# Inverse square roots of a decoder stack: power operations on GpSimd in place of eight polynomial steps on VectorE

## The chip, the cores and the metric

One Trainium2 chip, all 8 cores, one program. Two cores share a row of the batch: each takes a window of 384 tokens (three tiles of 128) and they exchange nothing. The metric is the device time of the slowest core, in microseconds.

## What is computed

The reference adds to x a causal attention, then a cross attention, then six decoder layers on a layer norm of x. The front of the kernel does the first two and is hardly touched here. Each of the six layers does this (16 heads of 64, model width 128, local windows of 32 tokens):

```python
def l2norm(t):
    return t / jnp.maximum(jnp.linalg.norm(t, axis=-1, keepdims=True), 1e-12)
...
q = l2norm(q) * qs
k = l2norm(k) * ksc
...
q = q * cos * scale + rotate_half(q) * sin * scale
k = k * cos * inv + rotate_half(k) * sin * inv
out = local_attention(q, k, v)
...
var = ((x - mu) ** 2).mean(-1, keepdims=True)
xn = (x - mu) / jnp.sqrt(var + 1e-05) * g + bln
a, gate = jnp.split(xn @ W1 + b1, 2, -1)
return a * jax.nn.gelu(gate, approximate=False) @ W2 + b2
```

So a layer needs, for each tile of 128 tokens, 32 inverse head norms per token (16 heads, q and k) and one inverse standard deviation per token.

## The kernel before

The stack treats 18 tiles, t = 0 to 17: three per layer, six layers. Every engine has a program of its own, a list written out by hand, and the engines meet at semaphores only. `body(step)` is the unit of each list: it holds most of the work of the layer step - 1 and, in its last part, the first tile's start of the layer `step`. An instruction that waits holds up all that stands behind it in its engine's list. "Scores part" below is the first half of a body (attention of the three tiles), "junction" the stretch where one layer's feed-forward runs beside the next layer's first projections.

What happens to a tile's q and k, by halves h (8 heads, 512 columns) and kind (0 for q, 1 for k):

- TensorE projects (`project`, L895 to L897: three products, since the weights and the input are split into a high and a low part) into a PSUM bank.
- ScalarE squares the bank into `sq` (L1147). VectorE sums the squares by head into `ssq` (`square_sum`, L1411), multiplies the bank by the cosine table into `qk_c` (`cos_part`, L1398) and by the sine table into `qk_s` (`sin_part`, L1405).
- VectorE turns the 32 sums of a tile into inverse roots `nrm` in eight steps (`root(t, n)` for n = 0 to 7, which calls `root_steps`, L150 to L166): an integer estimate and two quadratic corrections. The steps are small, 128x32, each waits for the one before, and they stand scattered between larger work in VectorE's list.
- GpSimd adds `qk_s` to `qk_c` (`rotate`, L1305) and multiplies by `nrm` (`normalise`, L1311). GpSimd can start the product only when `roots_ready` has counted the tile.
- TensorE transposes the result (L905), ScalarE copies it (L1163, L1169), TensorE makes the scores (L923, L935). VectorE takes maximum and difference (`score_max` L1441, `score_sub` L1447), ScalarE the exponential (L1174), VectorE its sum and inverse (L1453, L1458), GpSimd the product (`normalise_prob`, L1316). TensorE transposes that (L946), attends (L964) and projects out (L975).

Then the feed-forward of a tile: VectorE adds (L1465), TensorE shifts (L984, L986), VectorE makes statistics and moments `f_mv` (L1470, L1471, L1476) and the inverse deviation `f_rstd` in eight steps of 128x1 (`ffn_root`), then `f_n` (`ffn_norm`, L1490, L1492). TensorE transposes it (L992), ScalarE copies it with gain and bias (L1193), TensorE makes gate and value (L997), ScalarE the GELU (L1199), VectorE the product `f_h` (L1499), TensorE the output (L1015), VectorE the sum into `stream` (L1507). From `stream` TensorE transposes the next layer's input (L879), which ScalarE and VectorE split into `x_high` and `x_low` (L1389).

GpSimd also makes the low part of the next layer's projection weights, six pieces of 128x512 a layer (`low_part`, L267). TensorE's first projections of a layer wait for them by `w_low_ready`.

The eight steps use three more small buffers per kind of root (`root_w`, `root_u`, `root_c` and `f_w`, `f_u`, `f_c`).

Of the kernel before, what the change touches and what calls it, by code (L numbers as in the profile page):

```python
# [173 lines left out]
def decoder(nc, a, out):  # L174
    with ExitStack() as ctx:
        def sb(name, shape, dt=F32):
# [20 lines left out]
            qk_s=sb("qk_s", [P, 2, INNER]),  # L197
        )
# [71 lines left out]
def front(nc, part, ctx, a, k):  # L270
# [451 lines left out]
def stack(nc, part, a, k, out):  # L722
# [20 lines left out]
    def sems(name, n=2):  # L743
# [8 lines left out]
    root_w = sb("root_w", [P, 2, 2 * HH])  # L752
    root_u = sb("root_u", [P, 2, 2 * HH])
    root_c = sb("root_c", [P, 2, 2 * HH])
# [10 lines left out]
    f_u = sb("f_u", [P, 1])  # L765
    f_c = sb("f_c", [P, 1])
# [13 lines left out]
    root_done, roots_ready = sem("root_steps"), sem("roots_ready")  # L780
# [10 lines left out]
        sem("ffn_" + n) for n in ("x_shifted", "stats_made", "moments_ready", "root_steps", "normed"))  # L791
# [62 lines left out]
    def tensor_program(pe, front_program):  # L854
# [12 lines left out]
        def transpose_x(t):  # L867
# [4 lines left out]
            if t == 0:  # L872
                pe.wait_ge(k["s_shift_zero"], 2)
# [422 lines left out]
    def pool_program(pool):  # L1296
# [15 lines left out]

        def normalise_prob(t, h):
            pool.wait_ge(inverse_ready[h], t + 1)
            x = heads(prob[:, h, :])
            pool.tensor_tensor(x, x, bcast(pinv[:, h, :], 2, 64), ALU.mult).then_inc(prob_ready[h], 1)  # L1316

        def body(step):
            if on(step - 1):
# [4 lines left out]
                normalise_prob(t + 2, 1)  # L1324
                low_weights(t + 2, 1, 0)
# [9 lines left out]
            if on(step):  # L1335
                t = WTILES * step
                rotate(t, 0, 1)
                normalise(t, 0, 0)
                normalise(t, 0, 1)
# [5 lines left out]
                rotate(t + 1, 1, 0)  # L1345
                normalise(t + 1, 0, 1)
# [8 lines left out]
                rotate(t + 2, 1, 1)  # L1355
                normalise(t + 2, 1, 1)
# [4 lines left out]
                normalise(t + 2, 1, 0)  # L1361
                normalise_prob(t + 1, 1)
# [11 lines left out]
    def vector_program(dve, front_program):  # L1374
# [41 lines left out]

        def root(t, n):

            if n == 0:
                for h in range(2):  # L1420
                    for kind in range(2):
                        dve.wait_ge(summed[kind][h], t + 1)
                need(dve, roots_ready, t)
            else:
                dve.wait_ge(root_done, (ROOT_STEPS - 1) * t + root_input(n))
            if n == 1:
                for h in range(2):
                    for kind in range(2):
                        need(dve, normed[kind][h], t - 1)
            ins = root_steps(dve, n, flat(ssq[:, :, :]), 1e-24, ALU.max, flat(root_w[:, :, :]), flat(root_u[:, :, :]),  # L1430
                             flat(root_c[:, :, :]), flat(nrm[:, t % 2, :, :]))
            ins.then_inc(roots_ready if n == ROOT_STEPS - 1 else root_done, 1)
# [80 lines left out]
        def body(step):  # L1513
            if on(step - 2):
                t = WTILES * (step - 2)
                ffn_root(t + 2, 2)
            if on(step - 1):
# [284 lines left out]
```

## Time and profile before

| what | value |
| --- | --- |
| time, median of 3 runs | 447.34 us (447.19 to 447.48) |
| span of the profiled execution, slowest core (core 6) | 446.6 us |
| spans of the eight cores | 442.5 to 446.6 us |
| what the median of the runs stands above this span | 0.74 us |
| busy: PE, DVE, ACT, POOL | 364.0, 372.7, 268.0, 268.5 us |
| instructions: DVE, POOL | 982, 248 |
| five full layers, from square sum to square sum | 60.76, 60.19, 60.22, 60.69, 60.20 us |
| mean granted TensorE clock of the core | 0.973 |

No time of its own is recorded for the profiled execution apart from its span, so the span is compared with the median of the runs. Engines: PE is TensorE's products, PEld its weight loads, DVE is VectorE, ACT is ScalarE, POOL is GpSimd, SP the queue that issues most DMAs. A row of the timeline gives the start in us from the span's start, the duration in us, the engine, the line, the operation, the tiles by the program's names with sizes, a count if several were merged, and in brackets how long the engine stood idle before and what released it. Neighbouring instructions of one engine overlap a little, as one is read in while the other drains. A busy time is an average over stages with other limits, so the timelines of one layer are what to read.

### The profile page before, as it was taken

Reading aid. Unit: us, or ns where it says so; the run is one execution under the profiler, and the core shown is the slowest. Engines: PE = TensorE matmul, PEld = TensorE weight load, DVE = VectorE, ACT = ScalarE, POOL = GpSimd, SP = SyncE. Lnnn points to the kernel's source line nnn. Section 1 sums busy time; section 2 is a strip of 40 time slices with the busy share of each in tenths; the row PEclk is TensorE's granted clock in tenths of the full one; section 3 lists DMA queues with packets and bytes.
Section 4 is the critical chain, followed back from the end, with each engine's and each line's share of the span. In section 5 each row is a group of like instructions: output and inputs, shape, how many; then the busy total and the mean of one; then the engine's idle time right before and its main releaser. Section 6 shows DMA issues by size and latency. Waiting matters only on the chain.

```text
span 446.6 us, 13673 instructions; the slowest of 8 cores (442.5 to 446.6 us)
## 1 busy us (share of the span) xinstructions
PE 364.0 (81%) x5292; PEld 290.6 (65%) x5292; DVE 372.7 (83%) x982; ACT 268.0 (60%) x524; POOL 268.5 (60%) x248
## 2 busy tenths in 40 slices
PE   5745889877898897899878988789898789887893
PEld 2623566566777676777667766667776678666783
DVE  2584778999789998799997899986999978999753
ACT  1441455465873776756768657677477676674751
POOL 1394233778646686746886466766479773678400
PEclk9795999999999999999999999999999999999996
DMA  8930000520004420005500055100254000120000
GB/s 188 214 146 1 0 1 2 183 71 23 1 3 139 152 81 4 1 10 198 165 4 1 3 178 167 27 4 2 55 178 139 3 3 1 37 77 23 1 10 12
DMA packets 8505, 28.00 MB, mean 63 GB/s; under 512 B 1323, under 2 KB 2296, under 8 KB 6904
## 3 DMA queue, kind: packets, MB, share of 16 engines
q1 hardware_dynamic: 8208, 26.28, 19.3%
q10 hardware_dynamic: 232, 0.83, 0.8%
q8 instruction: 43, 0.70, 0.7%
q14 instruction: 22, 0.18, 0.1%
HBM read 18.26 MB, written 0.20 MB: 41 GB/s over the span
## 4 chain that ended last, share of the span: by engine, by line
DVE 46%; PE 23%; issue 15%; ACT 7%; POOL 5%; DMA 2%; DVEq 1%; POOLq 0%; ACTq 0%
DVE ssq L1411 7%; DVE qk_c L1398 6%; POOL qk_c L1311 4%; PE banks L997 4%; DVE qk_s L1405 4%; PE banks L964 3%; PE banks L975 3%; DVE f_h L1499 2%; DVE nrm L155 2%; DVE root_u L161 2%; DVE prob L1447 2%; ACT prob L1174 2%; PE banks L905 2%; DMA front_x<-in_x 2%; DVE f_c L159 1%
## 5 line engine op out<-in xcount | busy, mean ns | idle before, releaser
L1305 POOL TENSOR_TENSOR qk_c<-qk_c,qk_s 128x512 f32<-128x512 f32 x72 | 91.9, 1283 | 59.2 <-DVE qk_s L1405 59.2
L1311 POOL TENSOR_TENSOR qk_c<-qk_c,nrm 128x512 f32<-128x512 f32 x72 | 74.0, 1045 | 26.9 <-DVE nrm L166 26.4
L905 PE MATMUL banks<-const,qk_c 128*128 128x128 f32 x288 | 43.8, 278 | 17.7 <-POOL qk_c L1311 15.6
L895 PE MATMUL banks<-w_high,x_high 128*128 128x512 f32 x108 | 47.9, 444 | 8.3 <-DVE x_low L1389 4.9
L1147 ACT ACTIVATE sq<-banks 128x512 f32<-128x512 f32 x72 | 41.5, 597 | 21.1 <-PE banks L897 20.3
L1316 POOL TENSOR_TENSOR prob<-prob,pinv 128x512 f32<-128x512 f32 x36 | 37.6, 1045 | 25.4 <-DVE pinv L1458 25.2
L1398 DVE TENSOR_TENSOR qk_c<-banks,rot 128x512 f32<-128x512 f32 x72 | 48.5, 681 | 5.2 <-ACT sq L1147 5.0
L905 PEld LDWEIGHTS banks<-const,qk_c 128*128 128x128 f32 x288 | 32.1, 141 | 26.8 <-issue 20.6
L1405 DVE TENSOR_TENSOR qk_s<-banks,rot 128x512 f32<-128x512 f32 x72 | 48.3, 677 | 0.0
L1411 DVE TENSOR_REDUCE ssq<-sq 128x8 f32<-128x512 f32 x72 | 46.2, 675 | 0.0
L267 POOL TENSOR_TENSOR w_low<-w_raw,w_high 128x512 fp32r<-128x512 f32 x36 | 44.8, 1267 | 0.0
L896 PE MATMUL banks<-w_low,x_high 128*128 128x512 f32 x108 | 42.6, 394 | 0.0
L897 PE MATMUL banks<-w_high,x_low 128*128 128x512 f32 x108 | 42.5, 393 | 0.0
L964 PE MATMUL banks<-pbd,v_back 128*64 128x64 f32 x576 | 37.3, 228 | 1.1 <-ACT pbd L1182 1.1
L1453 DVE TENSOR_REDUCE psum<-prob 128x8 f32<-128x512 f32 x36 | 24.5, 681 | 16.4 <-ACT prob L1174 16.4
L975 PE MATMUL banks<-weights,attT 128*128 128x128 f32 x288 | 36.5, 276 | 0.7
L964 PE MATMUL banks<-pbd,v_own 128*64 128x64 f32 x576 | 36.0, 222 | 0.2 <-issue 0.2
L975 PEld LDWEIGHTS banks<-weights,attT 128*128 128x128 f32 x288 | 34.4, 191 | 1.8 <-issue 1.3
L964 PEld LDWEIGHTS banks<-pbd,v_back 128*64 128x64 f32 x576 | 30.1, 137 | 6.8 <-issue 3.6
L1169 ACT COPY kT<-banks 128x512 f32<-128x512 f32 x36 | 21.0, 585 | 20.8 <-PE banks L905 20.7
L1174 ACT ACTIVATE prob<-prob 128x512 f32<-128x512 f32 x36 | 22.8, 633 | 13.9 <-DVE prob L1447 13.8
L935 PE MATMUL banks<-kT,qT 64*32 64x64 f32 x2304 | 31.0, 224 | 0.0
(163 smaller groups left out, 871.8 us busy)
## 6 DMA issues: line engine op xcount, KB each, us to landing
w_raw<-in_weights SPq DMA_DIRECT2D x6, 1536.0 KB, 6.6
v_back<-v_own SPq DMA_DIRECT2D x36, 192.0 KB, 2.9
weights<-in_weights SPq DMA_DIRECT2D x6, 1049.0 KB, 7.0
v_back<-v_own SPq DMA_DIRECT2D x24, 64.0 KB, 2.6
front_only<-in_front_consts ACTq DMA_DIRECT2D x1, 772.5 KB, 7.7
front_packed<-in_front_weights SPq DMA_DIRECT2D x1, 487.0 KB, 9.5
front_x<-in_x SPq DMA_DIRECT2D x1, 256.0 KB, 7.5
const<-in_consts SPq DMA_DIRECT2D x1, 192.0 KB, 7.8
```

The source lines that it names most:

```text
L267: pool.tensor_tensor(k["w_low"][:, cols], k["w_raw"][:, cols], k["w_high"][:, cols].bitcast(F32), ALU.subtract).then_inc(k["w_low_ready"][ ...
L895: pe.matmul(bank[b][:, :], x_high[:, tok], w_high[:, cols], start=True, stop=False)
L896: pe.matmul(bank[b][:, :], x_high[:, tok], w_low[:, cols], start=False, stop=False)
L897: pe.matmul(bank[b][:, :], x_low[:, tok], w_high[:, cols], start=False, stop=True).then_inc(projected[kind][h], 1)
L905: last = pe.transpose(bank[b][:, P * c:P * c + P], qk_c[:, t % 2, kind, P * pair:P * pair + P], ident)
L964: last = pe.matmul(dst[64 * hp:64 * hp + 64, :, wpar, :], v, pbd[:, h, 2 * hp + c // 2, :, q0:q0 + WIN], start=True, stop=True)
L975: last = pe.matmul(bank[OUT_BANK][:, 0:D], attT[:, c, :], W(t, "wo")[:, D * c:D * c + D], start=(c == 0), stop=(c == PAIRS - 1))
L1305: pool.tensor_tensor(x, x, qk_s[:, kind, cols], ALU.add).then_inc(rotated[kind][h], 1)
L1311: pool.tensor_tensor(x, x, bcast(nrm[:, t % 2, h, HH * kind:HH * kind + HH], 2, DH), ALU.mult).then_inc(normed[kind][h], 1)
L1398: dve.tensor_tensor(heads(qk_c[:, t % 2, kind, HALF * h:HALF * h + HALF]), heads(bank[PROJ_BANK[h][kind]][:, :]), bcast(table(t, 2 * kind) ...
L1405: dve.tensor_tensor(dst[:, :, ::-1, :], b, bcast(table(t, 2 * kind + 1).rearrange("p (r d) -> p r d", r=2), 1, HH), ALU.mult).then_inc(tur ...
L1411: dve.tensor_reduce(ssq[:, h, HH * kind:HH * kind + HH], heads(sq[:, h, kind, :]), AX.X, ALU.add).then_inc(summed[kind][h], 1)
```

## The change

The four functions that did the roots on VectorE go, and two on GpSimd come. `inverse_norms(t)` waits for the four square sums of the tile, clamps all 32 into `root_w` and raises them to the power -0.5 in one `tensor_tensor` against a constant `minus_half`. `ffn_inverse(t)` adds the epsilon to the variance and does the same for one column. A semaphore `clamped` frees `ssq`, one count per tile, and `square_sum` now waits for it. `root_w` has two slots. The front's own layer norms keep the eight steps.

```diff
+        pool.memset(k["minus_half"][:, :], -0.5).then_inc(k["s_shift_zero"], 1)
...
+        def inverse_norms(t):
+            for h in range(2):
+                for kind in range(2):
+                    pool.wait_ge(summed[kind][h], t + 1)
+            n = t % 2
+            pool.tensor_scalar(root_w[:, n, :], ssq[:, :, :].rearrange("p h n -> p (h n)"), 1e-24, None,
+                               ALU.max).then_inc(clamped, 1)
+            pool.wait_ge(clamped, t + 1)
+            if t == 0:
+                pool.wait_ge(k["s_shift_zero"], 3)
+            pool.tensor_tensor(nrm[:, n, :, :].rearrange("p h n -> p (h n)"), root_w[:, n, :],
+                               k["minus_half"][:, 0:1].broadcast_to([P, 4 * HH]), ALU.pow).then_inc(roots_ready, 1)
+
+        def ffn_inverse(t):
+            pool.wait_ge(f_moments, t + 1)
+            pool.tensor_scalar(f_w[:, :], f_mv[:, 1:2], LN_EPS, 1.0, ALU.add, ALU.mult).then_inc(f_root, 1)
+            pool.wait_ge(f_root, 2 * t + 1)
+            need(pool, f_normed, t)
+            pool.tensor_tensor(f_rstd[:, :], f_w[:, :], k["minus_half"][:, :], ALU.pow).then_inc(f_root, 1)
...
                 normalise_prob(t + 2, 1)
+                ffn_inverse(t + 1)
                 low_weights(t + 2, 1, 0)
...
                 rotate(t, 0, 1)
+                inverse_norms(t)
                 normalise(t, 0, 0)
+            if on(step - 1):
+                t = WTILES * (step - 1)
+                ffn_inverse(t + 2)
...
                 rotate(t + 1, 1, 0)
+                inverse_norms(t + 1)
                 normalise(t + 1, 0, 1)
...
                 rotate(t + 2, 1, 1)
+                inverse_norms(t + 2)
                 normalise(t + 2, 1, 1)
...
                 normalise(t + 2, 1, 0)
+                ffn_inverse(t)
                 normalise_prob(t + 1, 1)
...
             dve.wait_ge(squared[kind][h], t + 1)
+            need(dve, clamped, t)
             dve.tensor_reduce(ssq[:, h, HH * kind:HH * kind + HH], heads(sq[:, h, kind, :]), AX.X,
                               ALU.add).then_inc(summed[kind][h], 1)
...
         def ffn_norm(t):
-            dve.wait_ge(f_root, ROOT_STEPS * (t + 1))
+            dve.wait_ge(f_root, 2 * t + 2)
```

In VectorE's list the calls of `root` and `ffn_root` are left out and nothing else moves; the lists of TensorE, ScalarE and SP keep their order. Line numbers of the changed kernel are other than before: L1303 is `rotate`, L1309 `normalise`, L1316 and L1321 the clamp and the power of the norms, L1326 and L1329 the add and the power of the feed-forward, L268 `low_part`, L1334 `normalise_prob`, L1417 `low_x`, L1426 `cos_part`, L1433 `sin_part`, L1440 `square_sum`, L1493 and L1495 `ffn_norm`.

VectorE, scores part, from the second sum of squares of tile t+1 to the second sine product, before (here `x_low` is `low_x(t+2)`, `smax` and `prob` are the first half's scores of tile t):

```order
L1411 TENSOR_REDUCE ssq<-sq 128x8 x2
L1405 TENSOR_TENSOR qk_s<-banks,rot 128x8x2x32
L153 TENSOR_SCALAR root_w<-ssq 128x32
L1389 TENSOR_TENSOR x_low<-banks,x_high 64x128 x2
L155 TENSOR_SCALAR nrm<-root_w 128x32
L1441 TENSOR_REDUCE smax<-banks 128x8
L157 TENSOR_TENSOR root_u<-root_w,nrm 128x32
L1447 TENSOR_TENSOR prob<-banks,smax 128x512
L159 TENSOR_TENSOR root_c<-root_u,nrm 128x32
L1405 TENSOR_TENSOR qk_s<-banks,rot 128x8x2x32
```

and the same place with the change:

```order
L1440 TENSOR_REDUCE ssq<-sq 128x8 x2
L1433 TENSOR_TENSOR qk_s<-banks,rot 128x8x2x32
L1417 TENSOR_TENSOR x_low<-banks,x_high 64x128 x2
L1453 TENSOR_REDUCE smax<-banks 128x8
L1459 TENSOR_TENSOR prob<-banks,smax 128x512
L1433 TENSOR_TENSOR qk_s<-banks,rot 128x8x2x32
```

Four of the tile's eight steps stood ahead of the second sine product; none does now.

GpSimd, junction, from the last probability product of a layer to the first head products of the next, before:

```order
L1316 TENSOR_TENSOR prob<-prob,pinv 128x512
L267 TENSOR_TENSOR w_low<-w_raw,w_high 128x512 x3
L1305 TENSOR_TENSOR qk_c<-qk_c,qk_s 128x512 x2
L267 TENSOR_TENSOR w_low<-w_raw,w_high 128x512
L1305 TENSOR_TENSOR qk_c<-qk_c,qk_s 128x512
L1311 TENSOR_TENSOR qk_c<-qk_c,nrm 128x512 x2
```

and with the change:

```order
L1334 TENSOR_TENSOR prob<-prob,pinv 128x512
L1326 TENSOR_SCALAR f_w<-f_mv 128x1
L1329 TENSOR_TENSOR f_rstd<-f_w,minus_half 128x1
L268 TENSOR_TENSOR w_low<-w_raw,w_high 128x512 x3
L1303 TENSOR_TENSOR qk_c<-qk_c,qk_s 128x512 x2
L268 TENSOR_TENSOR w_low<-w_raw,w_high 128x512
L1303 TENSOR_TENSOR qk_c<-qk_c,qk_s 128x512
L1316 TENSOR_SCALAR root_w<-ssq 128x32
L1321 TENSOR_TENSOR nrm<-root_w,minus_half 128x32
L1309 TENSOR_TENSOR qk_c<-qk_c,nrm 128x512
L1326 TENSOR_SCALAR f_w<-f_mv 128x1
L1329 TENSOR_TENSOR f_rstd<-f_w,minus_half 128x1
```

The second tile's feed-forward inverse now stands ahead of three weight pieces, and the third tile's behind the first head product of the next layer.

## Rows read from the trace of the kernel before

**Rows 1.** Busy by stretch: length, PE, PEld, DVE, ACT, POOL, granted clock, DMA share, GB/s.
```profile
268.30:328.99 60.69, 51.70 (x834) 42.62 (x832) 54.72 (x145) 41.20 (x81) 40.86 (x37) 1.00 0.22 69
```

**Rows 2.** Groups of instructions: root steps, exponential (count, busy us, mean ns, idle before).
```profile
L1174 ACT ACTIVATE prob<-prob 128x512 f32<-128x512 f32 x36 | 22.8, 633 | 13.9 <-DVE prob L1447 13.8
...
L155 DVE TENSOR_SCALAR nrm<-root_w 128x32 int32<-128x32 int32 x18 | 15.1, 841 | 0.2
...
L159 DVE TENSOR_TENSOR f_c<-f_u,f_rstd 128x1 f32<-128x1 f32 x18 | 12.4, 691 | 0.2
...
L166 DVE SCALAR_TENSOR_TENSOR nrm<-root_w,nrm 128x32 f32<-128x32 f32 x18 | 3.4, 188 | 0.2
```

**Rows 3.** Timeline (start us, us, instruction), VectorE, scores part of the layer.
```profile
270.70 0.77 DVE L155 TENSOR_SCALAR nrm<-root_w 128x32 int32<-128x32 int32 x1
...
272.93 0.68 DVE L1405 TENSOR_TENSOR qk_s<-banks,rot 128x512 f32<-128x512 f32 x1
...
286.18 1.26 DVE L161 SCALAR_TENSOR_TENSOR root_u<-root_c 128x32 f32<-128x32 f32 x1
```

**Rows 4.** Timeline, GpSimd, scores part of the layer.
```profile
273.69 1.29 POOL L1305 TENSOR_TENSOR qk_c<-qk_c,qk_s 128x512 f32<-128x512 f32 x1 [2.27 <-DVE qk_s L1405]
275.40 2.04 POOL L1311 TENSOR_TENSOR qk_c<-qk_c,nrm 128x512 f32<-128x512 f32 x2 [0.42 <-DVE nrm L166]
...
286.12 1.27 POOL L1305 TENSOR_TENSOR qk_c<-qk_c,qk_s 128x512 f32<-128x512 f32 x1 [0.95 <-DVE qk_s L1405]
288.86 3.05 POOL L1311 TENSOR_TENSOR qk_c<-qk_c,nrm 128x512 f32<-128x512 f32 x3 [1.47 <-DVE nrm L166]
...
292.86 1.28 POOL L1305 TENSOR_TENSOR qk_c<-qk_c,qk_s 128x512 f32<-128x512 f32 x1
294.22 1.04 POOL L1311 TENSOR_TENSOR qk_c<-qk_c,nrm 128x512 f32<-128x512 f32 x1
```

**Rows 5.** Timeline, TensorE, scores part of the layer.
```profile
276.59 0.63 PE L905 MATMUL banks<-const,qk_c 128*128 128x128 f32 x4 [1.38 <-POOL qk_c L1311]
...
289.49 0.47 PE L923 MATMUL banks<-mask_r,ident_r 128*128 128x256 f32 x2 [1.94 <-DVE prob L1447]
...
295.40 0.63 PE L905 MATMUL banks<-const,qk_c 128*128 128x128 f32 x4 [0.70 <-POOL qk_c L1311]
...
300.01 0.30 PE L992 MATMUL banks<-const,f_n 128*128 128x128 f32 x1 [0.79 <-DVE f_n L1492]
```

**Rows 6.** Timeline, GpSimd, junction of two layers.
```profile
304.58 3.72 POOL L267 TENSOR_TENSOR w_low<-w_raw,w_high 128x512 fp32r<-128x512 f32 x3
...
318.98 1.29 POOL L1305 TENSOR_TENSOR qk_c<-qk_c,qk_s 128x512 f32<-128x512 f32 x1 [0.91 <-DVE qk_s L1405]
323.28 2.04 POOL L1311 TENSOR_TENSOR qk_c<-qk_c,nrm 128x512 f32<-128x512 f32 x2 [3.01 <-DVE nrm L166]
```

**Rows 7.** Timeline, TensorE, junction of two layers.
```profile
309.51 0.48 PE L895 MATMUL banks<-w_high,x_high 128*128 128x512 f32 x1 [0.68 <-issue]
...
321.03 0.47 PE L895 MATMUL banks<-w_high,x_high 128*128 128x512 f32 x1 [0.83 <-DVE x_low L1389]
...
323.91 0.30 PE L992 MATMUL banks<-const,f_n 128*128 128x128 f32 x1 [0.56 <-DVE f_n L1492]
```

**Rows 8.** Timeline, VectorE, junction of two layers.
```profile
305.99 0.21 DVE L1476 BATCH_NORM_AGGREGATE f_mv<-f_st 128x2 f32<-128x12 f32 x1
...
317.60 0.51 DVE L153 TENSOR_SCALAR root_w<-ssq 128x32 f32<-128x32 f32 x1
...
319.09 1.22 DVE L155 TENSOR_SCALAR nrm<-root_w 128x32 int32<-128x32 int32 x1
```

**Rows 9.** Timeline, GpSimd, a one-column fill before the front.
```profile
1.84 0.10 POOL L387 MEMSET front_vx<- 77x1 f32 x1
```

**Rows 10.** Timeline, VectorE, last tile: first and last of eight steps.
```profile
435.90 0.15 DVE L153 TENSOR_SCALAR f_w<-f_mv 128x1 f32<-128x1 f32 x1
...
437.05 0.16 DVE L166 SCALAR_TENSOR_TENSOR f_rstd<-f_w,f_rstd 128x1 f32<-128x1 f32 x1
```

More of the change, by code:

```diff
@@ L751, in stack @@
     nrm = sb("nrm", [P, 2, 2, 2 * HH])
-    root_w = sb("root_w", [P, 2, 2 * HH])
-    root_u = sb("root_u", [P, 2, 2 * HH])
-    root_c = sb("root_c", [P, 2, 2 * HH])
+    root_w = sb("root_w", [P, 2, 4 * HH])
     smax = sb("smax", [P, 2, HH])
@@ L790, in stack @@
     f_shifted, f_stats, f_moments, f_root, f_normed = (
-        sem("ffn_" + n) for n in ("x_shifted", "stats_made", "moments_ready", "root_steps", "normed"))
+        sem("ffn_" + n) for n in ("x_shifted", "stats_made", "moments_ready", "inverse_deviation_steps", "normed"))
     fT_made, fT_ready, gate_made, gate_ready, value_made, hidden_ready, f_out_made, f_added = (
@@ L1337, in body @@
                 rotate(t, 0, 1)
+                inverse_norms(t)
                 normalise(t, 0, 0)
+            if on(step - 1):
+                t = WTILES * (step - 1)
+                ffn_inverse(t + 2)
+            if on(step):
+                t = WTILES * step
                 normalise(t, 0, 1)
@@ L1415, in flat @@
             return ap.rearrange("p h n -> p (h n)")
[L1417 to L1432, printed above, removed]
         def half_scores():
@@ L1513, in body @@
         def body(step):
[L1514 to L1517, printed above, removed]
-                t = WTILES * (step - 1)
-                root(t, 3)
-            if on(step - 2):
-                t = WTILES * (step - 2)
-                ffn_root(t + 2, 3)
-            if on(step - 1):
-                t = WTILES * (step - 1)
-                root(t, 4)
-            if on(step - 2):
-                t = WTILES * (step - 2)
-                ffn_root(t + 2, 4)
-            if on(step - 1):
-                t = WTILES * (step - 1)
-                root(t, 5)
-            if on(step - 2):
-                t = WTILES * (step - 2)
-                ffn_root(t + 2, 5)
             if on(step - 1):
@@ L1537, in body @@
                 cos_part(t, 1, 1)
-            if on(step - 2):
-                t = WTILES * (step - 2)
-                ffn_root(t + 2, 6)
-            if on(step - 1):
-                t = WTILES * (step - 1)
-                root(t, 6)
-            if on(step - 2):
-                t = WTILES * (step - 2)
-                ffn_root(t + 2, 7)
-            if on(step - 1):
-                t = WTILES * (step - 1)
-                root(t, 7)
             if on(step - 2):
@@ L1680, in body @@
                 add_attention(t + 2)
-            if on(step):
-                t = WTILES * step
-                root(t, 0)
             if on(step - 1):
@@ L1692, in body @@
                 ffn_statistics(t + 2)
-            if on(step):
-                t = WTILES * step
-                root(t, 1)
             if on(step - 1):
@@ L1703, in body @@
                 t = WTILES * (step - 1)
-                ffn_root(t + 2, 0)
-            if on(step):
-                t = WTILES * step
-                root(t, 2)
-            if on(step - 1):
-                t = WTILES * (step - 1)
-                ffn_root(t + 2, 1)
         front_program(dve, lambda: low_x(0))
```

47 lines of the change are left out of this document (3 added, 44 removed).

## The prediction

> **What bounds the kernel now.** I read the busy time by stretch first, then the groups of instructions, then the three timelines of one layer, 268.30 to 328.99 us of the profiled execution; the five full layers repeat within 0.6 us. In that layer VectorE is busy for 54.72 of 60.69 us, TensorE for 51.70, GpSimd for 40.86 [rows 1]. TensorE's granted clock is 1.00 there, the 2.4 GHz level, so no term comes from it. TensorE therefore stands still for about 9.0 us a layer, and the reader is to see what ends its larger stops. Three stand in the scores part: 1.38 us for GpSimd's head product, 1.94 us for VectorE's score difference, 0.79 us for the feed-forward norm f_n [rows 5]. Three stand where two layers meet: 0.68, 0.83 and 0.56 us [rows 7]. No single engine is the bound; it is a loop VectorE to GpSimd to TensorE, and the root steps sit in it twice. They fill VectorE's queue, and GpSimd waits for their last (1.47 and 3.01 us [rows 4, 6]).
>
> **What is removed.** VectorE loses 288 instructions: sixteen steps for each of 18 tiles. The eight groups of head-norm steps run from 15.1 us busy (841 ns each) down to 3.3 us and add up to 54.0 us; the eight of the feed-forward, from 12.4 us (691 ns each) down to 2.7 us, add up to 35.2 us [rows 2]. That is 89.2 us, 5.0 us a tile, a fifth of the span. The means are so far apart because a step that works on SBUF alone ends with a running GpSimd product: root_u starts at 286.18 and takes 1.26 us, to 287.44, while the GpSimd sum that began at 286.12 takes 1.27 us, to 287.39 [rows 3, 4]; the same step takes 0.188 us where nothing is in its way [rows 2]. So the stops vanish with the steps.
>
> **What is added.** GpSimd gets, per tile, a clamp and a power of 32 columns for the norms, and an add and a power of one column for the feed-forward. Each depends on the one before. Clamp: 0.10 us fixed, as a one-column fill [rows 9], plus 32/512 of a product's 1.02 us [rows 4] makes 0.17, say 0.18. From an end to the start of a dependent instruction on GpSimd takes 0.08 us (the sum from 292.86 lasts 1.28 us, the product follows at 294.22 [rows 4]). No row shows a power. Low end: it costs a product's rate, 0.17 us. High end: it costs GpSimd what the eight steps cost VectorE, times 1.5, the ratio of the 1.02 us product [rows 4] to VectorE's 0.68 us on the same 512 columns [rows 3]: 8 x 0.188 x 1.5 = 2.3 us. I take the middle, **1.2 us**, because it does more work per element than a product but pays the fixed part once. One column: between 0.10 us and 8 x 0.15 x 1.5 = 1.8 us [rows 10]; I take 0.30, near the fill, since the fixed part rules there. So one norm inverse holds GpSimd for 0.18 + 0.08 + 1.2 + 0.08 = 1.54 us, one feed-forward inverse for 0.12 + 0.08 + 0.30 + 0.08 = 0.58 us.
>
> The Trainium skill, "GPSIMD Engine Reference", section on performance pitfalls for Q7 kernels, says that a chain of dependent fp32 operations costs 4 cycles an element for each link. Eight links on 32 elements at the page's 1.2 GHz would make 0.85 us, an estimate, so about 1.0 us with a fixed part, and the total would come out some 3.6 us lower than mine. No run here shows it yet.
>
> **Scores part, six times.** Ahead of the second sine product of tile t+1 four root steps go; by its place in the queue it ends 1.2 us earlier, of which the stopped step at 270.70 is 0.77 us [rows 3]. GpSimd's sum, which waited for it, starts at 272.5 instead of 273.69, ends at 273.75, and the inverse follows to 275.3, against 275.40: 0.1 us won [rows 4]. TensorE's 1.38 us stop stays. From there GpSimd runs without a pause. The sum at 286.12 no longer waits 0.95 us for VectorE: it starts at 285.1, ends at 286.35, and with 1.54 us the products start at 287.9 against 288.86: 0.96 us won [rows 4]. Meanwhile VectorE, rid of eight more steps, has the score difference ready near 285 instead of 289.3, and TensorE's 1.94 us stop goes: scores(t+1,1) start at 287.5 [rows 5]. The next bound is GpSimd's queue: the products from 287.9 and what follows to the product at 294.22 end 1.0 us earlier, so TensorE's transposes at 295.40 start at 294.4 [rows 4, 5]. The feed-forward inverse comes next and is ready at 294.84, while f_n stands in VectorE's queue behind the sum of the third tile's exponentials. That sum needs three ScalarE instructions of some 0.6 us, the exponential (0.633 us [rows 2]) last, after the transposes end at 295.0, and 0.6 us of its own, so it ends at about 297.65 and covers the inverse by 2.8 us. The probability product behind the inverse starts at 294.84 against 295.2, and TensorE's queue covers it by some 0.15 us only. f_n ends at 298.3, its transpose starts at 298.4 against 300.01 [rows 5]. **Gain 1.6 us, 6 times: 9.6 us.**
>
> **Junction, five times.** GpSimd takes the feed-forward inverse of tile t+1 ahead of three weight pieces (3.72 us [rows 6]). The moments, made by VectorE, end at 306.20 [rows 8]. Shifted by 1.6 this is 304.6; the product ahead of the pieces ends at 304.6 - 1.6 = 303.0, so GpSimd waits 1.6 us, and the second weight piece ends at 304.7 + 0.58 + 2 x 1.24 = 307.8. TensorE's projection wants it at 309.51 - 1.6 = 307.9 [rows 7]: nothing gained, nothing lost. At 319.09 the 1.22 us step [rows 8] no longer holds up x_low, so TensorE's 0.83 us stop goes. The step at 317.60 [rows 8] goes too, 0.4 us in the queue, so the sine product behind it, and with it GpSimd's sum of 318.98 [rows 6], comes 2.0 us earlier, at 317.0. But GpSimd now has in one row that sum (to 318.25), the norm inverse (319.8), a product (320.8) and the feed-forward inverse (321.4), and f_n on VectorE waits for the last, with all of VectorE's queue behind it. f_n ends at 322.15 and its transpose starts at 322.3 against 323.91 [rows 7]: again 1.6 us, so the 0.8 is given back in a new stop of 1.4 us. **Gain 0.**
>
> **Edges.** Tile 0 has no step before it to share the queue with; GpSimd waits there for the roots too, and I put the gain at 0.6 us. In the last tile the eight steps run alone, from 435.90 to 437.21 = 1.31 us [rows 10]; 0.1 + 0.58 replaces them: 0.6, and 0.2 for the tile before, 0.8 us.
>
> Sum: 9.6 + 0 + 0.6 + 0.8 = 11.0 us. The span of 446.6 becomes 435.6; the median of the runs stands 0.74 us above this span, so **436.3 us**. The price of the 32-column power is on the path in every tile (two of three in the scores part, one at the junction): 18 us per us of it. Zero gain is at 1.2 + 11.0 / 18 = 1.8 us.
>
> **Rivals.** (1) **A cheap power**, 0.5 us: 18 x 0.7 = 12.6 us more, 424 us. For it: it is one instruction, and TensorE's 9.0 us of stops a layer leave room. [...] (2) **GpSimd's queue takes the place of VectorE's**, slower: at the 2.3 us end the head products start 1.1 us later each time, and 18 x 1.1 - 11.0 = +8.8 us, 456 us. It decides from 1.8 us upward. For it: GpSimd takes 1.5 times VectorE's time on the same work [rows 3, 4], and has no pause between 275.40 and 296. The Trainium skill, "GPSIMD Engine Reference", section on engine selection, speaks for this rival: two-input elementwise work is about twice slower there than on VectorE. (3) **Eight separate passes** inside the power, each with a fixed part of 0.10 and 0.08 us: 2.3 + 8 x 0.18 = 3.7 us, 18 x 2.5 - 11.0 = +34 us, 481 us. (4) **It comes to nothing**: the price falls on the break-even, or VectorE's relief is hidden behind the exponentials of ScalarE as it is behind the transposes at 276.59; 447 us.
>
> **Chances.** Forecast (power 0.85 to 1.7 us) 0.36; cheap 0.19; GpSimd's queue 0.23; eight passes or worse 0.16; nothing 0.06. Faster by over 0.2% (what a measurement of this kernel can tell from no change) 0.55, same 0.06, slower 0.39. The forecast's own range is 429 to 446. The whole range goes from 424, the cheap case, to 480, which takes in the 2.3 us end and the ground up to the eight passes; outside it about 0.05 below and 0.14 above.
>
> **What would show it.** Right: the 128x32 power at 0.9 to 1.7 us, the one-column one near 0.3; VectorE's busy time near 285 us; the 1.94 us stop gone, the 1.38 us stop still there; a new stop of VectorE ahead of f_n at the junction, released by GpSimd. Wrong: a power above 1.8 us with every head product late; or GpSimd waiting as long for the square sums as it now does for the roots; or weight pieces that TensorE waits for at the junction.

## The result: 539.4 us in place of 447.3, and the profile after

| | before | changed kernel |
| --- | --- | --- |
| median of 4 runs | 447.32 us (447.19 to 447.48) | 539.4 us (538.15 to 540.23) |
| ratio | 1 | 1.2044 [1.2018, 1.2071] |
| spans of the eight cores | 442.5 to 446.6 us | 531.8 to 536.4 us |
| granted clock of the profiled core | 0.973 | 0.874 (all eight: 0.874 to 0.880) |
| instructions of VectorE, GpSimd | 982, 248 | 694, 321 |

The change made the kernel slower by 92 us, a fifth. The forecast of 436.3 us and its range up to 480 were both missed. In some runs of the experiments one or more cores show a lower granted clock than the rest; those cores are left out where spans are compared, and "the undisturbed cores" below means the others.

The page of the changed kernel, parts 1 and 4 (busy time of each engine, and the chain of work that ended last by engine and line):

```profile
span 536.4 us, 13495 instructions; the slowest of 8 cores (531.8 to 536.4 us)
...
PE 389.2 (73%) x5292; PEld 320.1 (60%) x5292; DVE 311.4 (58%) x694; ACT 268.0 (50%) x524; POOL 385.5 (72%) x321
...
POOL 45%; issue 20%; PE 16%; DVE 12%; ACT 4%; DMA 1%; POOLq 0%; DVEq 0%; ACTq 0%
```

GpSimd rose from 268.5 to 385.5 us and now makes up 45% of the chain. TensorE does the same 5292 products and yet is busy for 25 us longer: that is its clock, below. The groups of what the change added (count, busy us, mean ns, idle before), and of the first half of f_n:

```profile
L1321 POOL TENSOR_TENSOR nrm<-root_w,minus_half 128x32 f32<-128x32 f32 x18 | 98.3, 5459 | 1.5
L1329 POOL TENSOR_TENSOR f_rstd<-f_w,minus_half 128x1 f32<-128x1 f32 x18 | 10.0, 555 | 1.5
L1316 POOL TENSOR_SCALAR root_w<-ssq 128x32 f32<-128x32 f32 x18 | 5.3, 293 | 0.9
L1326 POOL TENSOR_SCALAR f_w<-f_mv 128x1 f32<-128x1 f32 x18 | 3.5, 192 | 18.9 <-DVE f_mv L1488 18.0
L1493 DVE TENSOR_SCALAR f_n<-mid,f_mv,f_rstd 128x64 f32<-128x64 f32 x18 | 11.5, 636 | 38.9 <-POOL f_rstd L1329 38.7
```

**The power of 32 columns takes 5.46 us, not 1.2.** All 18 of them lie on the chain that ended last, 98.3 us or 18% of the span. The timeline of one layer, GpSimd, shows where they stand in the queue (it answers to [rows 4, 6]):

```profile
303.96 5.46 POOL L1321 TENSOR_TENSOR nrm<-root_w,minus_half 128x32 f32<-128x32 f32 x1
309.56 1.04 POOL L1309 TENSOR_TENSOR qk_c<-qk_c,nrm 128x512 f32<-128x512 f32 x1
310.69 0.19 POOL L1326 TENSOR_SCALAR f_w<-f_mv 128x1 f32<-128x1 f32 x1
310.96 0.54 POOL L1329 TENSOR_TENSOR f_rstd<-f_w,minus_half 128x1 f32<-128x1 f32 x1
311.46 1.04 POOL L1309 TENSOR_TENSOR qk_c<-qk_c,nrm 128x512 f32<-128x512 f32 x1
...
326.81 5.46 POOL L1321 TENSOR_TENSOR nrm<-root_w,minus_half 128x32 f32<-128x32 f32 x1
332.42 2.04 POOL L1309 TENSOR_TENSOR qk_c<-qk_c,nrm 128x512 f32<-128x512 f32 x2
...
344.22 5.45 POOL L1321 TENSOR_TENSOR nrm<-root_w,minus_half 128x32 f32<-128x32 f32 x1
349.81 3.04 POOL L1309 TENSOR_TENSOR qk_c<-qk_c,nrm 128x512 f32<-128x512 f32 x3
...
367.77 3.75 POOL L268 TENSOR_TENSOR w_low<-w_raw,w_high 128x512 fp32r<-128x512 f32 x3
```

And TensorE's stops in the same layer (it answers to [rows 5, 7]):

```profile
312.96 0.45 PE L990 MATMUL banks<-const,f_n 128*128 128x128 f32 x1 [7.17 <-DVE f_n L1495]
...
333.60 1.09 PE L903 MATMUL banks<-const,qk_c 128*128 128x128 f32 x4 [6.64 <-POOL qk_c L1309]
...
352.00 0.63 PE L903 MATMUL banks<-const,qk_c 128*128 128x128 f32 x4 [3.60 <-POOL qk_c L1309]
...
370.42 0.47 PE L893 MATMUL banks<-w_high,x_high 128*128 128x512 f32 x1 [1.03 <-POOL w_low L268]
```

There is one long stop for each power. Two wait for the head product behind it; the longest, 7.17 us, waits for f_n. VectorE stands for 7.55 us ahead of f_n, for a feed-forward inverse that itself takes 0.8 us but has the power and a head product in front of it in GpSimd's queue (the rows from 303.96 to 310.96). The 1.94 us stop for the score difference [rows 5] is gone.

Busy by stretch, the same layer from one clamp to the next, and two stretches that begin where a power ends, so that the last 3.5 and 1.3 us of TensorE's stop lie in them (the columns are those of [rows 1]):

```profile
303.58:381.00 77.42, 57.21 (x833) 48.72 (x833) 44.75 (x97) 41.38 (x81) 60.24 (x48) 0.85 0.17 55
309.42:316.00 6.58, 3.04 (x12) 2.79 (x13) 4.31 (x7) 1.05 (x2) 4.70 (x6) 0.50 0.13 54
...
332.30:338.00 5.70, 4.40 (x15) 3.74 (x16) 2.12 (x5) 1.70 (x3) 5.58 (x6) 0.50 0.00 0
```

A layer went from 60.69 [rows 1] to 77.42 us. TensorE's idle time in it went from 9.0 to 20.2 us, and its busy time from 51.70 to 57.21 for as many products: after standing still for some 7 us it is granted 0.50, the 1.2 GHz level, where it had 1.00 in the whole layer before. Five layers, from first power to first power (81.37 to 457.32), take 375.95 us against 302.06 before, 73.9 of the 89.8 us by which the span grew; the rest lies outside them, in the sixth layer with its three powers and at the edges. Behind the stop of 3.60 us, too, the clock falls, but later: the first four transposes still take 0.63 us, and from 353.00 to 356.50 the granted clock is 0.51.

### The profile page after: what moved, and what is told of

It is laid out like the page before. It is cut to its first block, busy times and chain, and to the rows that moved or that the text cites. A ratio compares the mean times of both kernels' runs of the same rounds, so it can differ in the third digit from the quotient of the medians.

```text
span 536.4 us, 13495 instructions; the slowest of 8 cores (531.8 to 536.4 us)
## 1 busy us (share of the span) xinstructions
PE 389.2 (73%) x5292; PEld 320.1 (60%) x5292; DVE 311.4 (58%) x694; ACT 268.0 (50%) x524; POOL 385.5 (72%) x321
## 4 chain that ended last, share of the span: by engine, by line
POOL 45%; issue 20%; PE 16%; DVE 12%; ACT 4%; DMA 1%; POOLq 0%; DVEq 0%; ACTq 0%
POOL nrm L1321 18%; POOL qk_c L1303 8%; POOL qk_c L1309 5%; POOL w_low L268 5%; POOL prob L1334 4%; PE banks L903 4%; DVE ssq L1440 2%; PE banks L995 2%; DMA front_x<-in_x 1%; DVE qk_s L1433 1%; POOL f_rstd L1329 1%; PE banks L893 1%; ACT prob L1172 1%; POOL root_w L1316 1%; DVE qk_c L1426 1%
## 5 line engine op out<-in xcount | busy, mean ns | idle before, releaser
L1303 POOL TENSOR_TENSOR qk_c<-qk_c,qk_s 128x512 f32<-128x512 f32 x72 | 91.6, 1280 | 54.0 <-DVE qk_s L1433 53.8
L903 PE MATMUL banks<-const,qk_c 128*128 128x128 f32 x288 | 57.4, 342 | 67.6 <-POOL qk_c L1309 66.6
L1321 POOL TENSOR_TENSOR nrm<-root_w,minus_half 128x32 f32<-128x32 f32 x18 | 98.3, 5459 | 1.5
L903 PEld LDWEIGHTS banks<-const,qk_c 128*128 128x128 f32 x288 | 42.4, 175 | 78.3 <-issue 73.1
L1309 POOL TENSOR_TENSOR qk_c<-qk_c,nrm 128x512 f32<-128x512 f32 x72 | 74.1, 1044 | 3.0
L893 PE MATMUL banks<-w_high,x_high 128*128 128x512 f32 x108 | 54.9, 508 | 5.6 <-POOL w_low L268 5.1
L1426 DVE TENSOR_TENSOR qk_c<-banks,rot 128x512 f32<-128x512 f32 x72 | 48.6, 682 | 8.7 <-ACT sq L1145 8.5
L1440 DVE TENSOR_REDUCE ssq<-sq 128x8 f32<-128x512 f32 x72 | 47.0, 676 | 10.9 <-ACT sq L1145 10.7
L1334 POOL TENSOR_TENSOR prob<-prob,pinv 128x512 f32<-128x512 f32 x36 | 37.6, 1046 | 17.0 <-DVE pinv L1470 16.8
L1433 DVE TENSOR_TENSOR qk_s<-banks,rot 128x512 f32<-128x512 f32 x72 | 48.1, 675 | 0.0
L894 PE MATMUL banks<-w_low,x_high 128*128 128x512 f32 x108 | 47.7, 442 | 0.0
L895 PE MATMUL banks<-w_high,x_low 128*128 128x512 f32 x108 | 47.2, 437 | 0.0
L268 POOL TENSOR_TENSOR w_low<-w_raw,w_high 128x512 fp32r<-128x512 f32 x36 | 45.0, 1274 | 0.0
L1161 ACT COPY qT<-banks 128x512 f32<-128x512 f32 x36 | 21.2, 588 | 46.9 <-PE banks L903 46.2
L990 PE MATMUL banks<-const,f_n 128*128 128x128 f32 x18 | 6.0, 334 | 40.6 <-DVE f_n L1495 40.5
```

Of the source, the lines that this page charges most:

```text
L268: pool.tensor_tensor(k["w_low"][:, cols], k["w_raw"][:, cols], k["w_high"][:, cols].bitcast(F32), ALU.subtract).then_inc(k["w_low_ready"][ ...
L893: pe.matmul(bank[b][:, :], x_high[:, tok], w_high[:, cols], start=True, stop=False)
L903: last = pe.transpose(bank[b][:, P * c:P * c + P], qk_c[:, t % 2, kind, P * pair:P * pair + P], ident)
L1303: pool.tensor_tensor(x, x, qk_s[:, kind, cols], ALU.add).then_inc(rotated[kind][h], 1)
L1309: pool.tensor_tensor(x, x, bcast(nrm[:, t % 2, h, HH * kind:HH * kind + HH], 2, DH), ALU.mult).then_inc(normed[kind][h], 1)
L1321: pool.tensor_tensor(nrm[:, n, :, :].rearrange("p h n -> p (h n)"), root_w[:, n, :], k["minus_half"][:, 0:1].broadcast_to([P, 4 * HH]), AL ...
```

## The experiments

Theory A was that the price of the power makes the slowdown, and that each us of it is on the path in every tile. Its rivals were B, that the new places in GpSimd's queue and the new waits cost as much, whatever the instruction; C, that the feed-forward inverse does it; and D, that part of it is TensorE's clock. After e3 one more was formed, E: that one inverse's place at the junction has a price of its own. A ratio is that to the kernel before, with its 95% interval; the timelines of an experiment are those of one undisturbed core. Line numbers in an experiment can be a few other than in the changed kernel.

### e1_mult and e8_mult_again: the power replaced by a product

```diff
-                               k["minus_half"][:, 0:1].broadcast_to([P, 4 * HH]), ALU.pow).then_inc(roots_ready, 1)
+                               k["minus_half"][:, 0:1].broadcast_to([P, 4 * HH]), ALU.mult).then_inc(roots_ready, 1)
```

The inverse roots of the head norms are left out; the feed-forward's stay. All instructions, waits and queues are the changed kernel's.

> The changed kernel with the power over the 32 norm columns made a product over the same columns; it leaves out the inverse roots of the head norms, all waits and places stay. Theory A (the price of the 128x32 power, 5.46 us, on the path of each of the 18 tiles): about 18 x 5.2 = 94 us less than the changed kernel's 539.4, so 445 us or less, and by the sum of the prediction at a price of 0.2 us, with the measured 0.85 us feed-forward inverse, about 425 us. Theory B (the new places in GpSimd's queue and the new waits are what costs, whatever the instruction): still 480 us or more. TensorE's granted clock: back near 0.97 if it fell only because of the long stops.

> e1_mult again (the norm power made a product, leaves out the inverse roots of the head norms), since its only undisturbed timing had one run. Theory A and the sum of the prediction at this price: 427 to 433 us, ratio about 0.965. If the ratio is above 0.99, the structure of the change gains nothing.

```profile
L1321 POOL TENSOR_TENSOR nrm<-root_w,minus_half 128x32 f32<-128x32 f32 x18 | 4.3, 241 | 1.5
```

Measured in e1: median 440.1 us; lowest run 432.74 us; the undisturbed cores span 425.6 to 432.5 us. In e8: 435.3 us (lowest 432.7), ratio 0.9688 [0.9623, 0.9753], clock about 0.97, some 2 us above what was expected. Theory B, which asked for 480 us or more, falls. One operation code, 5.22 us dearer 18 times (94 us), makes the whole step from below 447 to 539 us: with a cheap operation in its place the change is faster than the kernel before. The spans differ by some 105 us (about 429 against 531.8 to 536.4), 11 more than was put in. Busy by stretch for one layer of e1, between two of its products in the power's place:

```profile
245.97:304.12 58.15, 50.79 (x833) 42.50 (x832) 44.45 (x97) 40.87 (x81) 44.58 (x49) 1.00 0.23 73
```

TensorE's 833 products take 50.79 us at a clock of 1.00 here, and 57.21 us at 0.85 in the changed kernel.

### e2_pow8 and e12_pow4: a part of the columns raised to the power

```diff
+            pool.tensor_tensor(y[:, 0:8], root_w[:, n, 0:8],
+                               k["minus_half"][:, 0:1].broadcast_to([P, 8]), ALU.pow)
+            pool.tensor_tensor(y[:, 8:4 * HH], root_w[:, n, 8:4 * HH],
+                               k["minus_half"][:, 0:1].broadcast_to([P, 4 * HH - 8]), ALU.mult).then_inc(roots_ready, 1)
```

The other 24 columns (28 in e12, where 4 stands for 8) get a product, so their roots are left out.

> As e1_mult, but 8 of the 32 columns are a true power and the other 24 a product in a second instruction; it leaves out the inverse roots of those 24. From 0.56 us for one column and 5.46 us for 32 the power costs 0.158 us a column, so 8 columns 1.67 us and both instructions some 1.95 us. Theory A with 18 us per us of price: e1_mult + 18 x 1.7 = about 30 us above e1_mult, near 455 us, close to the kernel before. Theory B: no difference from e1_mult beyond the time of one small instruction, under 8 us. A slope well under 18 would say that part of the price is covered.

> As e2_pow8 with 4 of the 32 columns a true power (the inverse roots of the other 28 left out): price 0.56 + 3 x 0.158 = 1.03 us for the power and 0.23 us for the product, 1.26 us together, the price the prediction took. Theory A, linear between e1_mult (0.24 us, 433) and the changed kernel (5.46 us, 539), 20 us per us: 454 us. If the first microsecond were covered, as no row of before excludes, it would stay near 433 to 440.

Groups in e2:

```profile
L1322 POOL TENSOR_TENSOR nrm<-root_w,minus_half 128x8 f32<-128x8 f32 x18 | 30.2, 1678 | 1.5
...
L1324 POOL TENSOR_TENSOR nrm<-root_w,minus_half 128x24 f32<-128x24 f32 x18 | 4.1, 225 | 0.0
```

and in e12:

```profile
L1322 POOL TENSOR_TENSOR nrm<-root_w,minus_half 128x4 f32<-128x4 f32 x18 | 18.8, 1046 | 1.5
...
L1324 POOL TENSOR_TENSOR nrm<-root_w,minus_half 128x28 f32<-128x28 f32 x18 | 4.2, 232 | 0.0
```

e2: 470.4 us, ratio 1.044 [1.0358, 1.0521], clock 0.931 to 0.938. That is 15 us above the 455 that theory A expected: e1 had come out 8 us above the 425 taken for it, and e2 stands 38 us above e1 where 30 were expected. e12: median 460.82 us, lowest run 454.79 us; theory A expected 454, and the first microsecond is not covered. The power goes by columns: 0.555, 1.046, 1.678 and 5.459 us for 1, 4, 8 and 32 of them lie on a line of 0.40 us + 0.158 us a column within 0.02 us. The spans of undisturbed cores against the price of the two instructions:

| kernel | power and product, us | span, undisturbed cores, us |
| --- | --- | --- |
| e1, e8 | 0.24 | 425.6 to 432.6 |
| e12 | 1.28 | 445.9 to 454.4 |
| e2 | 1.90 | 463.5 to 468.7 |
| changed kernel | 5.46 | 531.8 to 536.4 |

With the middles 429, 450, 466.5 and 534 the slope over the whole is (534 - 429) / (5.46 - 0.24) = 20.1 us per us, about 20 in the first step and 19 in the last; between e12 and e2 it comes out steeper, some 27, on a difference of 0.62 us only. Against the 18 of the prediction that is one instruction on the path in every tile, and a little besides.

### e3_ffn_only and e4_norms_only: one of the two moves alone

The diff for e3 gives the norms their eight steps on VectorE back, as before, and takes `inverse_norms` off GpSimd's list; e4 does the same with the feed-forward's. The edit of GpSimd's list for e3:

```diff
                 rotate(t, 0, 1)
-                inverse_norms(t)
                 normalise(t, 0, 0)
...
                 rotate(t + 1, 1, 0)
-                inverse_norms(t + 1)
...
                 rotate(t + 2, 1, 1)
-                inverse_norms(t + 2)
```

and for e4:

```diff
                 normalise_prob(t + 2, 1)
-                ffn_inverse(t + 1)
                 low_weights(t + 2, 1, 0)
...
-            if on(step - 1):
-                t = WTILES * (step - 1)
-                ffn_inverse(t + 2)
...
                 normalise(t + 2, 1, 0)
-                ffn_inverse(t)
                 normalise_prob(t + 1, 1)
```

> The kernel before with only the feed-forward inverse on GpSimd (add and one-column power, in the changed kernel's places); the head norms keep their eight steps on VectorE. Theory A: 0.19 + 0.56 us and two handovers replace 35.2 us of VectorE's work; where GpSimd's queue delays it it costs up to 0.9 us, so 438 to 450 us. Theory C (the changed kernel's stop of VectorE ahead of f_n, 38.7 us in all for the feed-forward power, is the feed-forward inverse's own doing): 470 us or more.

> The kernel before with only the head norms' inverse on GpSimd; the feed-forward keeps its eight steps on VectorE. Theory A: close to the changed kernel, 525 to 545 us. Theory C: 500 us or less.

e3: 463.86 us (lowest 461.18), ratio 1.025 [1.014, 1.036], undisturbed cores about 456.5 us. e4: 518.01 us (lowest 515.58), ratio 1.1469 [1.1388, 1.155], spans 508.8 to 515.8 us. e3 missed what theory A expected (438 to 450), and stayed below theory C's 470: there is no long power in it, and it is slower than before. TensorE at a junction of e3:

```profile
268.00 0.30 PE L994 MATMUL banks<-const,f_n 128*128 128x128 f32 x1 [2.90 <-DVE f_n L1510]
```

GpSimd, the next junction:

```profile
326.53 1.04 POOL L1313 TENSOR_TENSOR qk_c<-qk_c,nrm 128x512 f32<-128x512 f32 x1 [2.58 <-DVE nrm L166]
327.65 0.19 POOL L1319 TENSOR_SCALAR f_w<-f_mv 128x1 f32<-128x1 f32 x1
327.93 0.55 POOL L1322 TENSOR_TENSOR f_rstd<-f_w,minus_half 128x1 f32<-128x1 f32 x1
```

The feed-forward inverse of the third tile stands behind a head product that still waits 2.58 us for VectorE's roots, so f_n is late by that and by the product: a stop of 2.90 us where [rows 7] has 0.56. A short instruction behind a waiting one costs what the one ahead waits for. In e4 (between what theory A and its rival expected) that place is free, and the stop ahead of f_n is 0.31 us again, but the stops for the head products stay at 2.01, 6.51 and 3.87 us. So with the long power in the queue, some 21 of the 92 us (539.4 - 518.0) hang on the move of the feed-forward, which has no dear instruction itself.

### e6_ffn_first: the changed kernel with the order at the junction turned

```diff
                 rotate(t, 0, 1)
-                inverse_norms(t)
-                normalise(t, 0, 0)
             if on(step - 1):
                 t = WTILES * (step - 1)
                 ffn_inverse(t + 2)
             if on(step):
                 t = WTILES * step
+                inverse_norms(t)
+                normalise(t, 0, 0)
```

> The changed kernel with one thing moved: at the junction GpSimd makes the third tile's feed-forward inverse ahead of the norm inverse and the first head product instead of behind them. Theory E (the queue behind the long power is what the moved feed-forward inverse pays: VectorE's stop ahead of f_n of 7.6 us, five times): the stop goes to under 2 us, VectorE's work behind it comes earlier, and the time falls by 10 to 25 us, to 515 to 530. Theory A alone: the head product is still late by the same power, so the gain is under 5 us.

520.93 us (lowest 520.47), ratio 1.1608 [1.1577, 1.164]: 18.5 us less than the changed kernel. GpSimd at the junction:

```profile
297.30 0.55 POOL L1329 TENSOR_TENSOR f_rstd<-f_w,minus_half 128x1 f32<-128x1 f32 x1
297.93 0.33 POOL L1316 TENSOR_SCALAR root_w<-ssq 128x32 f32<-128x32 f32 x1
298.35 5.46 POOL L1321 TENSOR_TENSOR nrm<-root_w,minus_half 128x32 f32<-128x32 f32 x1
```

The wait of VectorE ahead of f_n falls from 7.6 to 1.0 us at most, and the stop of 7.17 us becomes one of 3.60 us for the head products, 3.6 us a junction, five times 18. This is nearly all of the 21 us that e4 put on the move of the feed-forward, and bears theory E out. It isn't a cost beside that of the power: e1 has the inverse in the same place, behind a product of 0.24 us, and its stop ahead of f_n is 1.98 us.

### e7_ffn_only_first, e10_piece_first, e11_ffn_only_first_again: the cheap half, in the right place

e7 and e11 are e3 with e6's order (the feed-forward inverse ahead of the first head product; the norms' steps stay on VectorE). e10 also puts one weight piece ahead of the other junction inverse:

```diff
                 normalise_prob(t + 2, 1)
-                ffn_inverse(t + 1)
                 low_weights(t + 2, 1, 0)
+                ffn_inverse(t + 1)
                 low_weights(t + 2, 0, 0)
```

> The kernel with only the feed-forward inverse on GpSimd, and at the junction the third tile's inverse ahead of the first head product instead of behind it. Theory E: e3_ffn_only was about 10 us slower than before because f_n came 2.5 us later at each of five junctions; without that it is level with before or a little faster, ratio 0.99 to 1.00. Rival: the 0.56 us power and its handovers cost by themselves at the other two tiles; then it stays 1% or more slower.

> e7_ffn_only_first with GpSimd's next weight piece ahead of the second tile's feed-forward inverse, in the 1.65 us in which GpSimd waits for the moments. TensorE's stop of 1.02 us for a weight piece at each junction should shrink to the 0.7 us that x_low leaves, or less: 1.5 to 5 us faster than e7_ffn_only_first, 436 to 440 us. If GpSimd's queue was no bound there: the same as e7.

> e7_ffn_only_first again beside e10 and with more rounds: ratio 0.980 to 0.990 to the kernel before.

e7: 444.07 us (lowest 440.51), ratio 0.9847 [0.9797, 0.9896]. e11, the same kernel on another chip: 443.6 us (lowest 439.34), 0.9843 [0.9782, 0.9903]. e10: 442.03 us (lowest 441.45), 0.9819 [0.977, 0.9868]. They are **faster than both kernels**, by 1.5 to 1.8% of the kernel before, a little more than theory E had given e7 (0.99 to 1.00). From e3 to e7 the order alone is worth 19.8 us. TensorE in e7, at a junction:

```profile
304.73 0.47 PE L897 MATMUL banks<-w_high,x_high 128*128 128x512 f32 x1 [1.02 <-POOL w_low L268]
...
316.24 0.47 PE L897 MATMUL banks<-w_high,x_high 128*128 128x512 f32 x1 [0.81 <-DVE x_low L1407]
```

and GpSimd ahead of the first of them:

```profile
301.29 0.19 POOL L1319 TENSOR_SCALAR f_w<-f_mv 128x1 f32<-128x1 f32 x1 [1.65 <-DVE f_mv L1494]
301.57 0.55 POOL L1322 TENSOR_TENSOR f_rstd<-f_w,minus_half 128x1 f32<-128x1 f32 x1
302.08 3.75 POOL L268 TENSOR_TENSOR w_low<-w_raw,w_high 128x512 fp32r<-128x512 f32 x3
```

GpSimd stands 1.65 us for the moments with the weight pieces queued behind, and TensorE then waits 1.02 us for the second piece. With one piece ahead of the inverse (e10) the wait for w_low leaves TensorE's list of waits, and undisturbed cores span 431.8 to 436.7 us against 435.3 to 439.0 of e11 on the same chip: about 2 us by their means, in the direction expected, which the two ratios, with intervals that overlap, don't tell apart. The 442.03 us are above the 436 to 440 expected.

### e5_warm and e9_warm_short: does the clock cost anything?

Products of 128x384 on constants, whose result is overwritten, fill TensorE's three long stops; nothing else differs from the changed kernel. In e5 they were 18, 9 and 19, in e9 8, 4 and 9:

```diff
             bank_turn(b, (qT_ready, kT_ready)[kind][h], t + 1)
+            for _ in range({(1, 0, 1): 8, (2, 0, 0): 4}.get((t % WTILES, h, kind), 0)):
+                pe.matmul(bank[b][:, 0:C_COLS], ident, const[:, :], start=True, stop=True)
...
             bank_turn(FT_BANK, fT_ready, t + 1)
+            for _ in range(9 if t % WTILES == 2 and t + 1 < TILES else 0):
+                pe.matmul(bank[FT_BANK][:, 0:C_COLS], ident, const[:, :], start=True, stop=True)
```

> The changed kernel, with idle products on TensorE in its three long stops of a layer (18 ahead of the transposes of tile t+1's first half of k, 9 ahead of those of tile t+2's first half of q, 19 ahead of the transpose of the third tile's f_n; each 0.33 us at the full clock, results overwritten by the transposes). They are meant to end before what TensorE waits for arrives. Theory A alone (the 5.46 us power on the path): no change, 539 us. Theory D (of the 92 us some 20 are the granted clock, which falls to 0.50 after a stop, 1.2 GHz, and makes the products behind it slower): the mean granted clock rises from 0.876 to above 0.95 and the time falls by 10 to 25 us, to 515 to 530.

> e5_warm's idle products take two passes each, so its 18, 9 and 19 lasted 11.8, 6.0 and 12.4 us instead of 6.0, 3.0 and 6.3 and held TensorE up. Here 8, 4 and 9, that is 5.3, 2.7 and 5.9 us, inside the stops of 6.6, 3.6 and 7.2 us. Theory D (some 20 of the 92 us are the granted clock): clock above 0.95 and 515 to 530 us. Theory A alone: 539 us, as changed.

e5 misfired: 575.6 us, ratio 1.282 [1.2784, 1.2857]. It held the clock at 0.977, but each of its products is recorded as two passes of 0.33 us, twice what I had counted, so the filling outlasted the stop that it should fill:

```profile
321.02 12.42 PE L992 MATMUL banks<-const 128*128 128x384 f32 x38
```

e9 stays inside the stops: 530.45 us, ratio 1.1795 [1.1724, 1.1867], undisturbed cores 520.6 to 527.3 us at clock 0.95 to 0.97. The timeline of TensorE, and then the busy times in a stretch of 5.70 us from the end of the same stop on:

```profile
317.41 5.32 PE L901 MATMUL banks<-const 128*128 128x384 f32 x16
...
324.11 0.66 PE L905 MATMUL banks<-const,qk_c 128*128 128x128 f32 x4 [1.38 <-POOL qk_c L1313]
```

Busy by stretch:

```profile
324.11:329.81 5.70, 5.58 (x94) 4.65 (x95) 3.85 (x8) 4.31 (x8) 5.70 (x6) 1.00 0.17 45
```

The head product comes as late as before, so the stop is the same 6.7 us, 5.3 of them filled. But what follows it runs at 1.00, and four transposes take 0.66 us where they took 1.09. The time falls by 9 us by the medians, by 11 if the two ratios are applied to 447.3 us, half of the 20 that theory D had put on the clock, and ends at the edge of its 515 to 530 us. So about 10 of the 92 us are TensorE's clock, brought on by the stops; the other 80, by subtraction, go with the stops themselves. The 10 us may be a little low: the four products put into the third stop leave 2.88 us of it open, and eight transposes behind it still take 1.81 us, where they took 1.90.

## Why the prediction was wrong

**The step that failed is the price of the power.** "I take the middle, 1.2 us": it measured 5.46 us. Even the high end, 2.3 us, and the 3.7 us of rival (3) were below it, so the range could not hold: the price lies past rival (3), and the time past the top of the range, where the chances had left 0.14. Both ends had been built from what other operations do per element, a product's rate and the eight steps of VectorE, and neither says anything of how GpSimd computes a power; no run here shows that either. The Trainium skill, "GPSIMD Engine Reference", section on performance pitfalls for Q7 kernels, has 4 cycles an element on an fp32 dependent chain, from which the prediction worked out an estimate of about 1.0 us; the trace doesn't bear that estimate out for this operation, whose 32 columns alone take 32 x 0.158 = 5.1 us. The measurement decides. The eight steps on VectorE, which take 8 x 0.188 = 1.5 us where nothing is in their way [rows 2], were 3.6 times cheaper than what replaced them.

By the prediction's own slope this term alone is 18 x (5.46 - 1.2) = 76.7 of the 103.1 us between forecast and result.

**The slope was nearly right.** "18 us per us of it": the four prices of the table give 20.1. One instruction in each of 18 tiles does lie on the path, and the chain lists all 18. Of the 105 us between e1 and the changed kernel 94 are the price itself, and the 11 that are left are about what e9 puts on the clock.

**Smaller terms were low.** The one-column power took 0.555 us, not 0.30, the add 0.19, not 0.12, the clamp 0.29, not 0.18: at most 18 x 0.44 = 7.9 us if all of it is on the path. With these and a price of 0.24 us the prediction's sum would be 436.3 - 17.3 + 7.9 = 426.9 us, against 432.7 measured, so it was also some 6 us too hopeful without the power. At 1.28 us, near the price that the prediction took, e12's undisturbed cores span about 450 us, against 442.5 to 446.6 before, and its lowest run takes 454.8 us: even at the predicted price the change would have been slower, not 11 us faster. With (445 - 429) / 20.2 = 0.79 us above e1's 0.24, break-even lies near 1.0 and not at 1.8 us.

**"so no term comes from it", said of TensorE's clock, fell.** It was read from a layer whose stops are all under 2 us. With stops of 3.6 to 7.2 us the clock fell to 0.50 behind them, which e9 prices at some 10 us.

**Junction.** "f_n on VectorE waits for the last, with all of VectorE's queue behind it": the mechanism was right, and the stop of 1.4 us is there, grown to 7.17 us with the price. But it was put too low. In e1, at a price of 0.24 us, the sum would have a stop of 0.4 us, 0.9 with the smaller terms as measured; TensorE shows

```profile
249.78 0.30 PE L990 MATMUL banks<-const,f_n 128*128 128x128 f32 x1 [1.98 <-DVE f_n L1495]
```

What I didn't weigh is that this inverse needn't stand there: e6 wins 18.5 us by its place alone. The stop of 1.03 us for w_low, where the sum had "nothing gained, nothing lost", is real and small (0.68 us before, [rows 7]).

**"So the stops vanish with the steps" holds by half.** VectorE's busy time fell by 61.3 us, from 372.7 to 311.4, and not by the 89.2 us that I summed to "near 285". Part of it is that neighbouring rows overlap, so that durations add up to more than busy time. Another part, 5.9 of the 27.9 us, is that the blocking moved on: the first half of f_n took 0.31 us before and takes 0.64 now, 1.02 us at the junction:

```profile
311.54 1.02 DVE L1493 TENSOR_SCALAR f_n<-mid,f_mv,f_rstd 128x64 f32<-128x64 f32 x1 [7.55 <-POOL f_rstd L1329]
```

It ends at 312.56, with the GpSimd product of 311.46 to 312.50. The Trainium skill, "SBUF — State Buffer", section on the two separate sides, says that VectorE and GpSimd share a port pair: a GpSimd instruction, or a VectorE one of some kinds (in a two-port mode, or with two SBUF inputs beside a GpSimd one that reads SBUF), holds it from its start to its end, and the other blocks. These rows and [rows 3, 4] agree: it isn't the root steps as such that are slow. Nor is it all of VectorE's work on SBUF: a sum of squares at 337.74, inside a GpSimd product of 337.66 to 338.71, takes its usual 0.68 us.

**Rivals.** Rival (2), GpSimd's queue in VectorE's place, is what happened, with a price beyond all that I gave it. Rival (1) is what e1 and e8 show: with an operation of 0.24 us the same kernel takes 433 to 435 us (424 was said for 0.5 us). There the signs named for the scores part hold as well: the 1.94 us stop is gone, and a stop of 1.42 us for the head product is where 1.38 was. One reading given for rival (2), that GpSimd "has no pause between 275.40 and 296", is that of the forecast; [rows 4] show two pauses there, 0.95 and 1.47 us.

What stays open: why the slope between e12 and e2 is steeper than elsewhere, and a term of about 8 us between the sum (436.3 + 76.7 + 7.9 + 10 = 530.9) and the 539.4 us. Some 6 us of it show in e1 too, which has no long stop, so most of it lies in gains that were put too high. Two differences of the junction would make about 5 us, an estimate that no run tested: f_n, blocked for 0.7 us, and the w_low stop, 0.35 us longer, five times each. A power on VectorE or a logarithm and exponential on ScalarE were not run.

## What to carry to other kernels

Before work is moved to another engine, measure the one operation that no row of the trace shows, alone: a product in its place, and a few of its columns, tell its price in two runs. When an instruction joins a queue in order, look at what stands ahead of it as well as behind: the feed-forward inverse takes 0.8 us and cost or won 18 to 20 us by its place. And where a change opens stops on TensorE that weren't there, the clock is a cost of its own.

## What the runs showed of the hardware

- A power on GpSimd, 128 partitions, f32: 0.56, 1.05, 1.68 and 5.46 us for 1, 4, 8 and 32 columns, that is 0.40 us and 0.158 us a column. A product of 32 columns in its place took 0.24 us, and a column of the 512-column product costs at most 1.04 / 512 = 0.002 us, nearly eighty times less.
- TensorE was granted 0.50 for the work right behind stops of 6.6 and 7.2 us, 0.51 from 1 us behind the end of a stop of 3.6 us, and 1.00 when products on constants filled the stop of 6.6 us up to its last 1.38 us.
- A product of 128x384 in f32 is recorded as two passes of 0.33 us each.
